# Expert inputs sorted once by scatters and read by a transposing transfer, and the scan's output products moved ahead of the experts

## The edit

The scan's output products move ahead of the experts: `from_scan(blk)` continues the PSUM bank that `shared_z(blk)` began, with the weights `cw` loaded in two halves. The base of the odd blocks stays in SBUF, that of the even blocks still goes to `based` and is read back during the experts. VectorE, not GpSimd, adds `c_b`. The token rows are sorted once: SP loads `xn1d` by blocks into a ring of three (`kx`), and GpSimd scatters each block four times to its rows in `xsd`, 64 scatters and 15 more that write zeros to the padding. An expert block then reads its 128 sorted rows by one transposing transfer issued by ScalarE, with no gather, TensorE transpose or copy. Its output is scattered by GpSimd to `yd`, now ordered by choice and token, so that the end reads the four rows of each token block in one plain transfer of 1 MB, twelve of them at once. The last ten weight casts are no longer held back until the scan ends.

```diff
-    yd = dram("yd", [NB * 128, D], BF16)
+    yd = dram("yd", [4 * T, D], BF16)
+    xsd = dram("xsd", [LANES * LROWS * 128, D], BF16)
...
-        xz = [sb(f"xz{i}", 112 + 4 * i if i < 4 else 144.5 + 4 * i, 1024, F32) for i in range(8)]
+        xz = [sb(f"xz{i}", (112, 116, 179, 183)[i], 1024, F32) for i in range(4)]
+        kx = [sb(f"kx{i}", (199.25, 201.25, 193.5)[i], 1024) for i in range(3)]
+        cw = [sb(f"cws{j}", (120, 24)[j], 4096) for j in range(2)]
...
-        lane_at = (0, 128, 32, 96)
+        lane_at = (0, 128, 152, 96)
...
-        xg = [sb(f"xg{i}", 24 + 2 * i if i < 4 else 144 + 2 * i, 1024) for i in range(8)]
...
+        xgt = [sb(f"xgt{i}", (199.25, 201.25, 187.5, 189.5)[i], 1024) for i in range(4)]
...
-        cw = sb("cws", 160.5, 8192)
-        rw = [[sb(f"rw{i}_{j}", (128 + 8 * i if i < 3 else 8 + 8 * i) + 2 * j, 1024) for j in range(4)] for i in range(6)]
...
+        ye = [sb(f"ye{i}", 122 + 2 * i if i < 3 else 193.5, 1024) for i in range(4)]
...
+        rw = [sb(f"rw{i}", (0, 128, 152, 96)[i % 4] + 8 * (i // 4), 4096) for i in range(12)]
+        bt = [sb(f"bt{i}", 64 - 32 * (i % 2) + 4 * (i // 2), 1024, F32) for i in range(16)]
...
+                def kx_load(blk):
+                    i = blk % 3
+                    if blk >= 3:
+                        e.wait_ge(kxs[i].s, kxs[i].at(blk - 3, 3))
+                    kxl[i].up(e.dma_start(out=kx[i][:, :], in_=xn1d[blk * 128:(blk + 1) * 128, :]), blk)
                 def xz_load(blk):
...
+                    xzl[blk % 4].up(e.dma_start(out=xz[blk % 4][:, :], in_=x1d[blk * 128:(blk + 1) * 128, :]), blk)
...
+                for i in range(2):
+                    e.wait_ge(xns[i].s, xns[i].at(14 + i))
+                for blk in range(3):
+                    kx_load(blk)
                 e.wait_ge(dv.s, dv.at("scan", 7))
-                for blk in range(4):
-                    xz_load(blk)
-                e.wait_ge(pe.s, pe.at("inv"))
-                for blk in range(4, 8):
-                    xz_load(blk)
+                xz_load(0)
+                xz_load(1)
+                for blk in range(3, 15):
+                    kx_load(blk)
+                e.wait_ge(dv.s, dv.at("tables"))
+                xz_load(2)
+                xz_load(3)
                 for blk in range(16):
                     e.wait_ge(dv.s, dv.at("base", blk, 1))
-                    bss[blk % 8].up(e.dma_start(out=based[blk * 128:(blk + 1) * 128, :], in_=xz[blk % 8][:, :]), blk)
-                    if 1 <= blk and blk + 7 < 16:
-                        xz_load(blk + 7)
...
+                    if blk % 2 == 0:
+                        bss[blk // 2 % 2].up(e.dma_start(out=based[blk * 128:(blk + 1) * 128, :], in_=xz[blk % 4][:, :]), blk)
+                    if 1 <= blk and blk + 3 < 16:
+                        if blk % 2:
+                            e.wait_ge(bss[blk // 2 % 2].s, bss[blk // 2 % 2].at(blk - 1))
+                        xz_load(blk + 3)
+                    if blk == 2:
+                        kx_load(15)
+                for i in range(2):
+                    e.wait_ge(bss[i].s, bss[i].at(12 + 2 * i))
+                for n in range(8, 40, 4):
+                    blk = n // 2 - 4
+                    e.wait_ge(pe.s, pe.at("h3", n))
                     btl[blk].up(e.dma_start(out=bt[blk][:, :], in_=based[blk * 128:(blk + 1) * 128, :]), blk)
...
                     cast_expert(done)
                     done += 1
                 e.wait_ge(dv.s, dv.at("scan", 7))
                 for j in range(4):
                     cast_load(s2l, ws2[:, j * 2048:(j + 1) * 2048], dI["ws2"][:, j * 2048:(j + 1) * 2048], j)
...
+                def cw_load(j):
+                    for q in range(2):
+                        lo = j * 4096 + q * 2048
+                        cast_load(cwl, cw[j][:, q * 2048:(q + 1) * 2048], dI["cw"][:, lo:lo + 2048], j, q)
+                cw_load(0)
...
+                def rows_out(n):
                     b = n % LANES * LROWS + n // LANES
...
+                    e.wait_ge(ac.s, ac.at("ye", n))
+                    e.wait_ge(dv.s, dv.at("ye", n))
+                    yds[n % 4].up(e.indirect_dma_start(
+                        out=yd[:, :], out_offset=bass.IndirectOffsetOnAxis(ap=sidx[:, b:b + 1], axis=0),
+                        in_=ye[n % 4][:, :], in_offset=None, bounds_check=last_slot, oob_is_err=False), n)
+                def sort_rows(j):
+                    if j >= 64:
+                        xps.up(e.indirect_dma_start(
+                            out=xsd[:, :], out_offset=bass.IndirectOffsetOnAxis(ap=padx[:, j - 64:j - 63], axis=0),
+                            in_=zrow[:, :], in_offset=None), j - 64)
+                        return
+                    blk, k = j // 4, j % 4
+                    if k == 0:
+                        e.wait_ge(kxl[blk % 3].s, kxl[blk % 3].at(blk))
+                    kxs[blk % 3].up(e.indirect_dma_start(
+                        out=xsd[:, :], out_offset=bass.IndirectOffsetOnAxis(ap=gidx[:, j:j + 1], axis=0),
+                        in_=kx[blk % 3][:, :], in_offset=None), blk, k)
+                po.up(e.memset(zrow[:, :], 0.0), "zrow")
+                e.wait_ge(dv.s, dv.at("pads"))
+                e.wait_ge(po.s, po.at("zrow"))
+                sorted_ = 0
+                for m in range(2, 32):
+                    e.wait_ge(pe.s, pe.at("sh1", m))
+                    for _ in range(1 + (m % 2 or m in (8, 16, 24, 30))):
+                        sort_rows(sorted_)
+                        sorted_ += 1
+                e.wait_ge(pe.s, pe.at("sh3", 31))
+                cw_load(1)
+                e.wait_ge(dv.s, dv.at("widx"))
+                e.wait_ge(cxl.s, cxl.at(len(pieces) - 1))
+                for n in range(2):
+                    weights13(n)
+                    weights2(n)
                 for blk in range(16):
...
+                    e.wait_ge(pe.s, pe.at("zsh", blk, 1))
+                    for _ in range(3):
+                        if sorted_ < 79:
+                            sort_rows(sorted_)
+                            sorted_ += 1
+                    if blk == 2:
                         e.wait_ge(dv.s, dv.at("tables"))
...
+                        weights13(2)
+                        weights2(2)
                 weights13(3)
...
+                e.wait_ge(dv.s, dv.at("base", 13, 1))
+                e.wait_ge(bss[0].s, bss[0].at(12))
                 weights2(3)
...
                 for n in range(NB):
...
                     if n + 4 < NB:
                         weights13(n + 4)
                     if 1 <= n and n + 3 < NB:
                         weights2(n + 3)
...
+                    if n:
+                        rows_out(n - 1)
+                rows_out(NB - 1)
...
+                def rows_in(n):
+                    b = n % LANES * LROWS + n // LANES
+                    if n >= 4:
+                        e.wait_ge(pe.s, pe.at("h3", n - 4))
+                    xgl[n % 4].up(e.dma_start_transpose(out=xgt[n % 4][:, :].rearrange("p (k t) -> p k t", k=8),
+                                                        in_=xsd[b * 128:(b + 1) * 128, :]), n)
+                for i in range(3):
+                    e.wait_ge(kxs[i].s, kxs[i].at(13 + (i + 2) % 3, 3))
+                e.wait_ge(xps.s, xps.at(14))
+                rows_in(0)
+                rows_in(1)
+                e.wait_ge(dv.s, dv.at("cb", 15))
+                rows_in(2)
+                rows_in(3)
...
                     ac.up(e.activation(se[n % 2][:, :], PS[1 + n % 2][:, :], AF.Silu), "se", n)
                     if n:
                         y_out(n - 1)
+                    if n + 4 < NB:
+                        rows_in(n + 4)
                 y_out(NB - 1)
+                for n in range(NB - 4, NB):
+                    e.wait_ge(yds[n % 4].s, yds[n % 4].at(n))
+                slots = yd.rearrange("(k b p) d -> b p k d", k=4, p=128)
+                for blk in range(16):
+                    i = blk % 12
+                    if blk >= 12:
+                        e.wait_ge(pe.s, pe.at("out", blk - 12, 1))
+                    rwl[i].up(e.dma_start(out=rw[i][:, :].rearrange("p (k d) -> p k d", k=4), in_=slots[blk]), blk)
...
                         split()
+                        pad_rows()
...
+                def with_cb(blk):
+                    i = blk % 4
+                    e.wait_ge(xzl[i].s, xzl[i].at(blk))
+                    dv.up(e.tensor_tensor(xz[i][:, :], xz[i][:, :], cbt[:, :], OP.add), "cb", blk)
                 def base_out(blk):
...
+                    i = blk % 4
+                    settle()
                     for h in range(2):
                         e.wait_ge(pe.s, pe.at("zsh", blk, h))
...
+                        v = xz[i][:, h * 512:(h + 1) * 512]
+                        dst = bt[blk][:, h * 512:(h + 1) * 512] if blk % 2 else v
```

(168 more changed lines are left out.)

99 lines of the change are left out of this document (12 added, 87 removed), and 2 rows, old and new, of the table _SHAPES.

## What the kernel has to compute

```python
def _L1_attn_ref(x, log_lambda, b_w, b_b, c_w, c_b):
    lam = jax.nn.sigmoid(jnp.exp(log_lambda))
    x_b = jnp.einsum('btd,ed->bte', x, b_w) + b_b
    # h = lam * h + (1 - lam) * x_b[t], for each t in turn; h_all keeps every h
    ...
    return jnp.einsum('btd,ed->bte', h_all, c_w) + c_b

def _L1_ffn_ref(x, gate_w, w1, w2, w3, ws1, ws2, ws3):
    # 16 experts of 1024 x 512, 4 chosen for each token, 2 of 4 groups
    weights, indices = _gate(xt, gate_w)
    c = jnp.zeros((T, N_EXPERTS)).at[jnp.arange(T)[:, None], indices].add(weights)
    h1 = jnp.einsum('td,edi->tei', xt, w1)
    h3 = jnp.einsum('td,edi->tei', xt, w3)
    y = jnp.einsum('tei,eid,te->td', jax.nn.silu(h1) * h3, w2, c)
    z = jax.nn.silu(xt @ ws1) * (xt @ ws3) @ ws2
    return (y + z).reshape(shape)

xn = _layernorm(x, axis=-1)
x = x + _L1_attn_ref(xn, ...) + _L1_ffn_ref(xn, ...)
```

## Baseline

| | |
|---|---|
| measured time, median of 3 | 1937.92 us (lowest 1936.48) |
| profiled execution: its time, its span | 1935.93 us, 1934.3 us (core 2, the slowest) |
| spans of the 8 cores | 1896.4 to 1934.3 us |
| PE, DVE, ACT, POOL busy | 94%, 46%, 21%, 27% of the span |
| chain of waits that ended last | PE 81%, DMA 5%, DVE 4% |
| moved by DMA | 325.87 MB, mean 168 GB/s |

### Its profile

How to read it: one execution, slowest core, us unless ns; L and a number is a source line. 1 busy time by engine, 2 the same in 40 slices (tenths; PEclk the granted TensorE clock), 3 DMA queues, 4 the chain that set the end, 5 groups by cost and what they waited for, 6 DMA issues and landing times.

```text
span 1934.3 us, 28776 instructions; the slowest of 8 cores (1896.4 to 1934.3 us)
## 1 busy us (share of the span) xinstructions
PE 1813.0 (94%) x9351; PEld 865.8 (45%) x9533; DVE 898.1 (46%) x1637; ACT 413.5 (21%) x638; POOL 523.7 (27%) x646
## 2 busy tenths in 40 slices
PE   5989999999999999999999989987899999999758
PEld 2534444444444444444444434433455555555323
DVE  5375555555523455555522685532344444444112
ACT  4542222222111222222200421100122222222000
POOL 1124121111100011111100220054555554553363
PEclk9999999999999999999999999999999999999979
DMA  9882588787777578888597999699676686673776
GB/s 233 165 224 112 116 132 127 117 130 114 127 175 166 108 120 123 121 122 124 81 199 160 154 133 134 74 313 315 226 216 207 176 302 194 158 253 107 251 217 215
DMA packets 121854, 325.87 MB, mean 168 GB/s; under 512 B 37808, under 2 KB 38192, under 8 KB 116464
## 3 DMA queue, kind: packets, MB, share of 16 engines
q0 software_dynamic: 76960, 216.45, 58.3%
q1 hardware_dynamic: 42448, 103.38, 15.7%
q10 hardware_dynamic: 2304, 4.20, 0.7%
HBM read 567.00 MB, written 112.98 MB: 352 GB/s over the span
## 4 chain that ended last, share of the span: by engine, by line
PE 81%; DMA 5%; DVE 4%; another core or an unknown queue 4%; issue 3%; ACT 1%; SPq 0%; POOL 0%; DVEq 0%; ACTq 0%; POOLq 0%
PE ps L1459 74%; DMA based<-xz 3%; PE ps L1463 3%; PE ps L1889 2%; DMA xt<-x 1%; PE ps L1913 1%; DVE ht L1189 1%; DMA xz<-x1d 0%; PE ps L1737 0%; DMA w13s<-w13d,widx 0%; DVE bt L1453 0%; PE ps L1472 0%; DVE hs L970 0%; DVE lnst L865 0%
## 5 line engine op out<-in xcount | busy, mean ns | idle before, releaser
L1459 PE MATMUL ps<-xta,strm 128*128 128x512 bf16 x2007 | 480.0, 379 | 3.2 <-DVE xt L993 1.1
L1459 PEld LDWEIGHTS ps<-xta,strm 128*128 128x128 bf16 x2048 | 200.2, 98 | 242.3 <-issue 1.5
L1459 PE MATMUL ps<-w13s,xgt 128*128 128x512 bf16 x1237 | 297.0, 383 | 7.1 <-DMA w13s<-w13d,widx 4.3
L1111 DVE TENSOR_TENSOR qt<-ps,wbc 128x512 bf16<-128x512 f32 x256 | 177.1, 692 | 195.3 <-PE ps L1463 148.2
L765 ACT ACTIVATE sil<-ps 128x512 bf16<-128x512 f32 x256 | 152.9, 597 | 450.0 <-PE ps L1463 249.1
L1459 PE MATMUL ps<-wds,act 128*128 128x512 bf16 x998 | 225.0, 379 | 1.4
L494 POOL DMA_DIRECT2D strm<-strm x128 | 68.1, 539 | 528.1 <-PE ps L1459 509.4
L1459 PEld LDWEIGHTS ps<-w13s,xgt 128*128 128x128 bf16 x1264 | 117.7, 98 | 121.2 <-issue 10.5
L1459 PE MATMUL ps<-w2s,aet 128*128 128x512 bf16 x606 | 147.9, 379 | 3.7 <-DVE aet L1444 1.6
L1459 PEld LDWEIGHTS ps<-wds,act 128*128 128x128 bf16 x1024 | 98.9, 98 | 115.2
L1116 DVE TENSOR_TENSOR mt<-qt,sil 128x512 bf16<-128x512 bf16 x256 | 109.0, 426 | 63.7 <-DVE qt L1111 33.6
(11 more groups left out here) (243 smaller groups left out, 1959.0 us busy)
## 6 DMA issues: line engine op xcount, KB each, us to landing
strm<-strm POOLq DMA_DIRECT2D x128, 304.0 KB, 6.4
w13d<-w POOLq DMA_DIRECT2D x64, 512.0 KB, 9.7
yd<-ye SPq DMA_DIRECT2D x79, 256.0 KB
w2d<-w POOLq DMA_DIRECT2D x32, 512.0 KB, 65.7
xt<-x SPq DMA_DIRECT2D x22, 512.0 KB, 19.4
xf<-xad SPq DMA_DIRECT2D x16, 512.0 KB, 5.5
wds<-wd POOLq DMA_DIRECT2D x32, 256.0 KB, 8.1
x1d<-xf SPq DMA_DIRECT2D x16, 512.0 KB, 4.7
```

Source lines behind the costliest of these rows:

```text
L1111: dv.up(e.tensor_tensor(qt[s][:, :], PS[2 + b][:, :], wbc[s][:, t], OP.mult), f"q{s + 1}", u, g)
L1459: return e.matmul(dst, lhsT, rhs, start=start, stop=stop)
```

## Timing with the edit

Change in run time: +8.2%.

The changed kernel is slower: the ratio to the kernel before is 1.082, 95% interval 1.067 to 1.098. The medians of all runs were 2136.99 us (2085.77 to 2259.66) against 1939.62 us. The medians still hold disturbed runs, which the ratio leaves out, so the ratio is the figure to use. The profiled execution took 2085.77 us; its cores differ much more than before, from 2001.8 to 2084.0 us, and core 5 was last.

A forecast was written before the change was run, and what follows sets the result against it. The prediction took TensorE to set the end, with transfers holding it up before and after the experts. Expert start 1410, experts 427 and end 88 summed to 1925 us, range 1868 to 1980, against 1927 measured before.

The forecast's parts named there:

- the transposing transfers, four blocks ahead, keep up: Expert stage: row transfers were expected not to delay blocks, as DMA is busy only 0.67 and each replaces an equal-byte gather.
- The expert block without row transposes: Expert stage: without eight row transposes, 24 products and four transposes take 5.40 us a block, 427 us instead of 450.
- The middle: Before the experts: 512 products, scatters queued behind weight casts, a wait of some 40 us; experts begin at 1410, 54 us later.
- The end: After the experts: 256 products and 64 gathers go, 25.2 MB remain to move; some 88 us instead of 128.
- The sum: Whole kernel: expert start 1410, plus experts 427, plus end 88, gives a span of 1925 us.
- this rival: Expert stage: transposing transfers slower than 5.4 us a block hold the experts, giving 1990 us or more; no separate chance given.
- slower: Whole kernel: the outcome of a changed kernel slower than before, outside the within-2% class; chance 0.22.
- The other rival: Middle: scatters run freely during the shared products, no 40 us stall, 1880 us, 3% faster; no separate chance given.

## Looking back

### Why the prediction was wrong

**The main cause.** The transposing transfer of the expert rows cost the time. With a plain transfer of the same bytes in its place, which leaves out the transposition, the kernel took 1.011 of the time before (interval 1.003 to 1.019) instead of 1.082, and the expert stage on the slowest core took 436 us instead of 578 us. With the transposing transfer kept and the later weight fetches left out, so that later blocks use the weights of the first four, the span was 1945.3 us (one execution), where the slowest core of the changed kernel had 2084.0 us, and no issue took over 4.01 us on any core. It is the two together: transposing transfers of 256-byte packets, and weight fetches on the same 16 DMA engines.

**The step that failed: "the transposing transfers, four blocks ahead, keep up, since DMA is busy only 0.67 of the expert stage and each replaces a gather of the same bytes".** Bytes were the wrong measure twice. A block is 1024 packets of 256 bytes instead of 128 of 2 KB, and on core 0 a transposing packet took 19.8 ns without the later fetches but 41.8 ns beside them; on core 5, which ended last, it took 70.4 ns. So a block was 1024 / 16 * 41.8 ns = 2.7 us of packet time on each of the 16 engines, and 4.5 us on core 5, where the plain rows were 128 / 16 * 97 ns = 0.8 us. Packet times can overlap, so these are not times for which an engine is taken. And a mean share says little of a stage whose weight fetches come in bursts: in one stretch of 26 us the software queue moved 5.85 MB in 785 packets, while ScalarE's queue got only 1028 small ones through. Four blocks ahead are 4 * 5.4 = 21.6 us of cover; the longest landing on core 5 was 51.5 us. In another stretch of 31 us core 5 moved only 103 GB/s while its transposing packets took 215 ns each: there the packets themselves are slow. By the Trainium skill, DMA: Bandwidth & Descriptors, section "Queues, rings and completion order", an engine takes turns between its queues by whole packets. The counts of the first stretch agree, 785 against 1028. Those of the second, 654 against 2075 at 103 GB/s, are not explained by turns alone. By the Trainium skill, Advanced Engine Details and Errata, section "X-Bar Transpose (TRN2)", transposing transfers are as fast as regular ones, at an expected 350 to 400 GB/s. The runs do not agree. Per packet time, 17.82 MB in 24.7% of 360 us make 200 GB/s without the later fetches, and 13.88 MB in 40.5% make 95 GB/s beside them; plain rows of 2 KB, 17.32 MB in 16.0%, make 301 GB/s even beside the fetches. The measurement decides.

**A step that was missing: where the issue stands.** The prediction did not ask what a slow issue does to the engine that makes it. In ScalarE's queue the next block's SiLU stood behind the issue: one of 24.49 us made it wait 24.02 us on core 5, and the longest issue of all, on core 4, took 29.4 us. The issue held up the SiLU, then VectorE's product, then TensorE, which waited 119.3 us in twelve stalls on core 5. With the same transfers issued by SyncE the ratio fell to 1.046 (1.037 to 1.056), and the waits that were left stood on rows that had not landed, 72.9 us on the slowest core. So, of the 7.1 points that go with the transposing transfer (1.082 less 1.011), about 3.6 need ScalarE as its issuer, and about 3.5 stay with rows that come late. Packets of 256 bytes without transposing gave 1.024 (1.016 to 1.033) from ScalarE, where rows of 2 KB gave 1.011 (1.003 to 1.019): the intervals overlap, so small packets are at most the smaller part.

**The stalls also slowed the products behind them.** After a stall the 24 products of a block took 7.32 us instead of 5.18. TensorE had been busy 5.22 of the 26 us before. The windows of core 5 at the start of that block and in a quiet stretch show a granted clock at the lower of its two levels, 1.2 GHz, and at the upper one, 2.4 GHz:

```profile
1537.00:1541.00 4.00, 4.00 (x10) 1.32 (x9) 0.42 (x1) 0.00 (x0) 1.03 (x1) 0.50 1.32 139
...
1568.00:1584.00 16.00, 16.00 (x85) 7.63 (x84) 5.31 (x9) 3.85 (x6) 8.95 (x10) 1.00 0.63 149
```

Over the expert stage of core 5 the granted clock was 0.88, where it was 1.00 with plain rows. TensorE was busy 453 us there, 23 us more than the 430.57 us of the run with plain rows.

**The expert block without row transposes: right.** 5.40 us a block, 427 us in sum, was forecast, and the undisturbed blocks start 5.40 us apart. With plain rows the stage took 436 us on the slowest core.

**The middle: nearly right in size, with one reading too narrow.** The prediction said that the scatters would stand behind the weight casts in the software queue until about 1250 us, that the output weights `cws` would land at 1310, that TensorE would wait some 40 us for them, and that the experts would begin at 1410. The first waited-for rows were released at 1252 us, TensorE waited 56.9 us for `cws` and went on at 1318.6, and the experts began at 1424. The 65.7 us that it gave to the last casts are the median of all 32. One reading behind it was too narrow. With plain rows and 37 of the 49 early scatters issued behind `cws`, TensorE went on at 1274.6 us but then waited 42.2 us for the base, and the experts began no earlier (ratio 1.005, 1.002 to 1.008, against 1.011, 1.003 to 1.019, with plain rows alone): moving `cws` ahead did not shorten the middle. Whether the bandwidth or the chains of waits sets that length was not taken apart.

**The end: right in size.** 88 us were forecast instead of 128; it took 82 us on core 5, and 96 us with plain rows.

**The sum.** 1410 + 427 + 88 = 1925 us missed in its middle term by 151 us; core 5 had 1424 + 578 + 82 = 2084 us. The prediction named this rival, with 1990 us or more, but tied it to transfers slower than the 5.4 us of a block. Most were not: the median landing on core 5 was 5.0 us. The bursts decided it, and the 22% given to "slower" were too few. The other rival, without the stall of 40 us, comes to 1885 us by the prediction's own terms, and not 1880. Even without the transposing transfer the gains in the experts (450 to 436 us) and at the end (128 to 96 us) do not quite pay for the middle, as the experts begin at 1420 us instead of 1356.

What stays open is why a transposing packet takes 1.6 to 3.5 times as long beside the fetches, why that differs so much between cores that run the same program, and whether a plain packet of the same size would show it too.

### What to carry to other kernels

Price a transfer by its packets and by what shares its engines, not by its bytes and the mean share: look at the stretches with the largest transfers, and compare the worst landing with the prefetch distance. Issue a transfer that may block from a queue that has no arithmetic behind it; here that alone was worth 3.6 points of 8.2. When work is moved from a quiet stage into a full one, moving one wait ahead of another may only rename the wait.

### What the runs showed of the hardware

- A DMA_TRANSPOSE of 128x1024 bf16 took 1.25 us to issue and 3.3 us to land (medians) without the later weight fetches, and up to 29.4 us to issue and 51.1 us to land beside them, on core 4 of the changed kernel.
- It moves as 1024 packets of 256 bytes. A packet took 19.7 to 21.2 ns without the later fetches and 32.3 to 70.4 ns beside them, depending on the core; a plain one of the same size beside the fetches took 17.7 to 18.0 ns.
- A plain transfer of the same 256 KB in packets of 2 KB took 0.326 us to issue (median), and 13.4 us at most to land, beside the same fetches.
- The end, 25 MB of rows in and output out, took 82 us on the changed kernel's last core, and 96 us with plain rows, where all cores reach it within some 17 us of each other. That their traffic meets there is an argument and was not tested.
